# Gathers issued ahead of the scatters, and the last token tile's store ahead of one weight load, in a one-core fused transformer block

## The diff under test

Two orders change; no operation is added or taken away.

- SP stores the last token tile (`keep_rows(8)`) before it issues the W1 load of block 4, not after it.
- In POOL's loop `gather(b + 6)` stands in front of `scatter(b)` for b from 0 to 17; before, it was `gather(b + 5)` for b from 1 to 18. So every gather from 6 to 23 is issued one scatter earlier. What it waits for (`turn_x(g - 3)`) is as before.

```diff
@@ sync
             load_w1(2, gathered=1)
             load_w1(3)
+            keep_rows(8)
             load_w1(4)
-            keep_rows(8)
             sp.wait_ge(s_owner, 2)
@@ gpsimd
             for b in range(NB):
                 if b == NF:
                     pool.wait_ge(s_tab, 4)
-                if 0 < b < NB - NF:
-                    gather(b + NF)
+                if b + NF + 1 < NB:
+                    gather(b + NF + 1)
                 if 2 <= b < NB - 2:
                     tell_filled(b - 2)
                 scatter(b)
```

## The computation

```python
h = concatenate([patch_embedding(x), (weight_l @ weight_r)[x_txt]], axis=1)
h = h + attention(layernorm(h))            # gated linear attention, 16 heads of 64
z = layernorm(h)
probs = softmax(z @ Wg)                    # 8 experts
top_vals, top_idx = top_k(probs, 2)        # normalised to sum 1
for each expert e, on the tokens that picked it:
    y = relu(z @ W1[e] + b1[e]) @ W2[e] + b2[e]      # 256 -> 512 -> 256
return h + sum of y * score over the two picks
```

## Baseline

| what | value |
|---|---|
| median of 3 runs | 343.54 us (342.97 to 344.21) |
| the profiled execution | 342.33 us |
| its span, first to last instruction | 340.6 us |
| mean granted TensorE clock | 0.995 of full speed |
| PE busy | 315.3 us, 93% of the span |
| POOL busy | 159.6 us, 47% |
| DMA moved | 38.45 MB, mean 113 GB/s |

### One profiled run, no edit

The page is one execution under the profiler, slowest core; times in us unless marked ns, Lnnn a source line. Parts: engine busy times, 40 slices in busy tenths (PEclk is TensorE's granted clock), DMA queues, the critical chain, the costliest instruction groups (busy, mean ns, idle before and its releaser), DMA issues.

```text
span 340.6 us, 7975 instructions
## 1 busy us (share of the span) xinstructions
PE 315.3 (93%) x2795; PEld 292.8 (86%) x2796; DVE 198.9 (58%) x421; ACT 141.7 (42%) x325; POOL 159.6 (47%) x228
## 2 busy tenths in 40 slices
PE   7888999999999999999999999999979797979980
PEld 7667998999999999999998888888879797979970
DVE  2057288658668684868888225887834353434326
ACT  1158653362243535233325244322725543545440
POOL 4990226133231611333302995758456565556662
PEclk9999999999999999999999999999999999999997
DMA  6981007023002060000000004118657576767468
GB/s 174 294 283 48 2 2 239 11 70 132 2 16 94 2 233 0 2 2 2 1 3 2 0 2 140 64 30 273 201 167 226 182 197 204 204 179 229 128 204 270
DMA packets 18470, 38.45 MB, mean 113 GB/s; under 512 B 2753, under 2 KB 9922, under 8 KB 18306
## 3 DMA queue, kind: packets, MB, share of 16 engines
q1 hardware_dynamic: 16002, 31.43, 30.4%
q0 software_dynamic: 2432, 6.56, 6.0%
HBM read 32.60 MB, written 5.37 MB: 112 GB/s over the span
## 4 chain that ended last, share of the span: by engine, by line
PE 72%; DVE 9%; issue 7%; DMA 3%; another core or an unknown queue 3%; ACT 2%; SPq 1%; ACTq 0%; POOL 0%; DVEq 0%; POOLq 0%
PE ps L779 8%; PE ps L517 8%; PE ps L691 8%; PE ps L707 7%; PE ps L951 7%; PE ps L519 7%; PE ps L518 7%; PE ps L671 3%; PE ps L673 3%; PE ps L672 2%; PE ps L531 2%; PE ps L966 2%; DMA pt<-patches 2%; PE ps L964 2%
## 5 line engine op out<-in xcount | busy, mean ns | idle before, releaser
L1397 DVE RECIPROCAL invU<-U 128x272 f32<-128x272 f32 x32 | 57.8, 1829 | 0.0
L517 PE MATMUL ps<-xnhi,wlo 128*128 128x272 f32 x192 | 57.6, 300 | 0.0
L1816 POOL TENSOR_TENSOR qA<-qraw,invU 128x544 f32<-128x544 f32 x16 | 22.5, 1404 | 72.8 <-DVE invU L1397 37.9
L519 PE MATMUL ps<-xnhi,whi 128*128 128x272 f32 x192 | 55.3, 288 | 0.0
L518 PE MATMUL ps<-xnlo,whi 128*128 128x272 f32 x192 | 55.3, 288 | 0.0
L951 PE MATMUL ps<-xt,w 128*128 128x128 f32 x384 | 47.5, 277 | 6.4 <-DVE xt L1673 5.8
L951 PEld LDWEIGHTS ps<-xt,w 128*128 128x128 f32 x384 | 44.9, 191 | 7.9 <-DVE xt L1673 6.3
L1404 DVE TENSOR_TENSOR pb<-ps,causal 128x592 uint32<-128x592 uint32 (+3 forms) x32 | 27.4, 856 | 25.7 <-PE ps L691 25.5
L1931 POOL DMA_INDIRECT yrows<-yb,scatter_u x24 | 26.7, 1111 | 27.2 <-DVE yb L1690 15.2
L517 PEld LDWEIGHTS ps<-xnhi,wlo 128*128 128x128 f32 x192 | 36.1, 188 | 0.8
L779 PE MATMUL ps<-wo,oT 128*128 128x264 f32 x144 | 36.6, 394 | 0.0
(11 more groups left out here) (235 smaller groups left out, 651.7 us busy)
## 6 DMA issues: line engine op xcount, KB each, us to landing
w<-w SPq DMA_DIRECT2D x32, 512.0 KB, 5.3
wraw<-w_attn SPq DMA_DIRECT2D x8, 384.5 KB, 3.6
yin<-yrows SPq DMA_DIRECT2D x8, 256.0 KB, 4.4
pt<-patches SPq DMA_DIRECT2D x5, 288.0 KB, 6.3
wv<-w_v SPq DMA_DIRECT2D x4, 256.0 KB, 3.2
oT<-w_ot SPq DMA_DIRECT2D x1, 1024.0 KB, 10.7
wo<-w_o SPq DMA_DIRECT2D x2, 512.0 KB, 12.1
b<-b SPq DMA_DIRECT2D x1, 1024.0 KB, 4.8
```

What stands on the lines that cost most here:

```text
L517: pe.matmul(dst, slo, mhi[n], start=(i == 0), stop=False)
L519: last = pe.matmul(dst, shi, mhi[n], start=False, stop=(i == len(pairs) - 1))
L1397: dve.reciprocal(invU[:, g * GT:(g + 1) * GT], U[:, g * GT:(g + 1) * GT]).then_inc(s_a, 1)
```

## On the chip

New time over old: 0.9881, so faster.

The changed kernel takes 339.88 us in the median of 14 runs, the kernel before 344.37 us in 14 runs beside it. With slow runs of both left out, the ratio is 0.9881, 95% interval 0.9851 to 0.9911: 1.2% faster, 4.1 us of 343.54. The forecast, 338.6 over 343.54, was a ratio of 0.9856, or 4.9 us. The profiled execution takes 338.37 us with a span of 336.6 us (before 342.33 and 340.6).

What follows compares the result with a forecast made beforehand. The prediction took the experts' timeline as the bound, with PE's signals held by POOL's issue rows. From 342.33, 1.1 (store) and 3.8 (gathers) off gave 337.4; the runs' median lies 1.21 higher: 338.6 us, eight-in-ten range 336.2 to 344.0.

Steps and rivals of the forecast that it cites:

- The holds are POOL's: Expert blocks: PE's signals are held until after POOL's last back-to-back DMA issue; basis of the forecast, chance 0.42.
- three coincidences: Blocks 5, 9 and 22: the copy starts 0.95, 0.88 and 0.72 us after POOL's last issue ends.
- only the store counts: Rival: the holds are not POOL's, so only the store's move gains; 342.4 us, chance 0.26.
- nothing happens: Rival: the store lands as late as before, gather(5) stays at 245.8 and the holds stay; 343.5 us, chance 0.16.
- The rule: Expert blocks: the hold follows POOL's last issue in a row and is shorter where that issue is missing.
- Part two: POOL's gathers one scatter earlier: long stalls shrink, 4.6 us back, 0.8 lost to short ones; -3.8 us, from 0 to -5.0.
- The cut of the row: Block 9: gather(12) needs the held turn_x(9) signal, so POOL's row ends with scatter(5); PE loses 0.22 instead of 1.72.
- Part one: Store ahead of W1(4): gather(5) issued 1.1 us earlier, so block 5 gains 1.1 us, from 0 to 2.56.
- landing 5.10 us after its issue: Block 5: gather(5) is there at 249.8, when up(4) ends, so PE's 1.28 and 0.58 us waits go.
- But `up(5)` waits for the copy at 253.20: Block 5: the copy follows POOL's row of issues, limiting the gain to 1.1 us, not PE's 1.9 of gaps.
- which moves by 1.1 as a whole: Block 5: POOL's whole row of issues shifts 1.1 us earlier with gather(5), giving the block's 1.1 us gain.
- The slower rival: Later blocks: POOL's issues close up, giving five long stalls instead of three and a short one; 345.8 us, chance 0.13.

Runs made afterwards that it cites:

- the gathers alone: Only POOL's new gather order, the store left after W1(4) as in the kernel before: ratio 0.987 (0.9806 to 0.9933) to the kernel before.

## Afterwards

### Why the prediction was right

**The holds are POOL's: right, and now shown.** It had been read from three coincidences. Breaking one row by one wait shortened that one step by the amount forecast (5.31 to 3.81, forecast 3.8 to 4.0), the same wait everywhere gave the whole gain without earlier data, and without scatters on POOL the lag shrank to 0.25 us. The times of the semaphore updates in the trace show that PE's signal itself is late, and not only what waits for it: in the kernel before, the update for `up(7)` stands at 262.56, 0.13 us before the end of its row, and the update for `up(8)` at 268.81, 2.68 us after it. The rivals "only the store counts" (342.4 us) and "nothing happens" (343.5) fall: the interval of the whole change and that of the gathers alone exclude both. The Trainium skill, Perfetto Trace Analysis, "Tensor Engine Instruction (MATMUL, LD_WEIGHTS)", says that the profiler estimates a matmul's end and that the semaphore update comes after it. As the whole cause of the lag this would have left 2.9 us with the same matmuls, and 0.25 was measured.

The rule is not complete. Not every signal that falls into a row of issues is held. In the kernel before, the signal of `down(1)` reached DVE at 248.09, inside the second issue of the row of five (POOL, DVE):

```profile
247.16 1.04 POOL L1931 DMA_INDIRECT yrows<-yb,scatter_u  x1 [0.30 <-issue]
...
248.09 0.42 DVE L1690 TENSOR_TENSOR yb<-ps,b 128x256 f32<-128x256 f32 x1 [0.89 <-PE ps L966]
```

In the gathers alone the copy for block 5 starts at 251.93, while POOL issues a scatter from 251.59 to 252.62, the fifth issue of its row. What decides which signal is held is not shown.

**Part two, -3.8 us: right in size.** The gathers alone measured 1 - 0.987 = 1.3%, 4.5 us of 343.54 (interval 2.3 to 6.7); the 17 steps gave back 3.4 in the profile of the changed kernel and 4.9 in that of the gathers alone. The cut of the row came as said: behind `up(5)`, every row that ends in front of a late copy ends with a scatter. The pattern was not the forecast one. I expected rows of three and a stall of 0.38 us every third block. What came is a row of two in most blocks, with about 1.1 us of lag each and steps a little over 3.44: 62.20 - 17 x 3.44 = 3.7 us of excess, where before 65.61 - 17 x 3.44 = 7.1 stood mostly in three steps (5.31, 5.39 and 5.35: 5.7 in excess). So the long stalls gave back 5.7 and not 4.6, and the short lags cost 3.7 - (7.1 - 5.7) = 2.3 more and not 0.8: that two misses of 1.1 and 1.5 us nearly cancel is luck. Nor does POOL's order fix the pattern: in the gathers alone 13 of the 17 steps take 3.42 to 3.53 us, the other four 3.70 to 4.11. In the changed kernel the copy follows the scatter's end by 0.14 us (258.20 + 1.41 = 259.61), not by 0.7 to 0.9; 0.38 of the difference is that scatter's issue, which takes 1.41 instead of 1.03.

**Part one, -1.1 us: right alone, and not additive.** The working up to the issue held. W1(4) went out at 241.54 (forecast 241.37) and no `up(4)` waited for it, so its price was 0. `gather(5)` went out 1.15 us earlier net of the row numbers, at 244.44 (forecast 244.7). By itself the move took 0.95 us off its step and 1 - 0.9961 = 0.4%, 1.3 us (0.2 to 2.5), off the time. Two steps behind the issue failed. The first is "landing 5.10 us after its issue": in the changed kernel `turn_x(5)` could start only 250.33 - 244.44 = 5.9 us after it, so that it stood 1.09 us, hardly less than the 1.28 before. Whether the rows or their signal were late is open; the held `add_b2(1)` starts at the same time, 250.38. The second is "But `up(5)` waits for the copy at 253.20", with the row of issues "which moves by 1.1 as a whole". In the kernel before, the last matmul of `down(2)`, which PE runs in front of `up(5)`, is

```profile
253.41 0.28 PE L966 MATMUL ps<-w2hi,hrhi 128*128 x1
```

The matmuls of `down(2)` follow each other by 0.12 us, so PE could have begun `up(5)` at about 253.5 in any case; the copy, done at 253.20 + 0.42 = 253.62, held it back by 0.2 at most. What set the step was the landing of `gather(5)`, the 0.58 us behind `turn_x(5)`, and `down(2)`. Of the 0.3 us that the step lost, 0.1 came from `turn_x(5)`, which starts 250.33 - 247.19 = 3.14 us behind `up(4)` instead of 250.97 - 247.75 = 3.22, and 0.2 from behind it. Nor did the row move as a whole: it has `gather(6)` second, and its four issues hold `down(1)`'s signal until 250.38. `add_b2(1)`, which `down(2)` needs, was done at 250.80, when `turn_x(5)` was (250.77), so that earlier rows alone could have moved `down(2)` from 251.34 to 250.80 at the best. The 0.57 us in front of `down(2)`, which the profile puts down to `add_b2(1)`, need not be its doing: 0.58 stand there before too, where `add_b2(1)` was done at 248.51. Beside part two the store so gave nothing that the runs resolve: the step into block 5 is 5.69 us with it and 5.72 without, the ratio 0.9881 and 0.987.

**The slower rival** had as its point one long stall more. None came: from `up(5)` to `up(22)` no step is above 3.9 us in the changed kernel's profile, against three of 5.3 to 5.4 before. ACT's "remote" waits are 3.5 us in all, under the 10 that were given as the mark.

### What to carry to other kernels

A wait that the profile calls "remote" on a one-core kernel can be a signal that came late: compare the waiting row with the ends of the last instructions of engines that it does not wait for, and look for a place where that engine's row is one shorter. Where POOL issues indirect DMAs back to back, a wait that breaks the row can be worth more than the earlier issue that it costs. Gains that are read from one row of issues don't add up when another part of the change rewrites that row.

### What was unexpected of the hardware

PE's signals to DVE and ACT came late while POOL issued indirect DMAs back to back: the copy started 2.88 us after `up`'s end with four issues in a row, 1.38 with three, 1.11 with a gather and a scatter, 0.25 with one issue per block. In the rows of three to five shown here the held instructions started 0.69 to 0.95 us after the last issue's end, but some signals inside such rows passed at once. What in the issuing holds them was not tried. In the steady pattern a scatter that began 0.31 us after a gather's end took 1.41 us where 1.03 is usual, and the held copy began 0.14 us after it.
